# Last cross attention: exponentials and totals per half of the heads

**Profiler page.** The page is one execution under the profiler, slowest core; times in us unless marked ns, Lnnn a source line. Parts: engine busy times, 40 slices in busy tenths (PEclk is TensorE's granted clock), DMA queues, the critical chain, the costliest instruction groups (busy, mean ns, idle before and its releaser), DMA issues. The chain is left out here.

```text
span 1067.4 us, 21735 instructions
## 1 busy us (share of the span) xinstructions
PE 735.4 (69%) x7915; PEld 532.9 (50%) x7915; DVE 737.8 (69%) x2340; ACT 446.7 (42%) x855; POOL 371.9 (35%) x471
## 2 busy tenths in 40 slices
PE   4788499366665749346499967785978999972242
PEld 2565244245554636323389724522568988860121
DVE  4799658789997356655478645667434699877885
ACT  3788452143332335222023334363524554533452
POOL 3554599523334231027344400001002223231553
PEclk9999799655555869655699967996978999985555
DMA  8600000011100032011544320000000000000000
GB/s 289 226 2 2 1 1 1 0 47 55 56 8 1 2 65 34 1 43 50 157 162 149 106 75 1 1 1 1 0 2 2 2 3 3 3 2 0 10 10 20
DMA packets 23419, 42.56 MB, mean 40 GB/s; under 512 B 2658, under 2 KB 13507, under 8 KB 22580
## 3 DMA queue, kind: packets, MB, share of 16 engines
q1 hardware_dynamic: 21044, 36.50, 10.2%
q0 software_dynamic: 2272, 4.69, 1.4%
HBM read 22.56 MB, written 8.40 MB: 29 GB/s over the span
## 5 line engine op out<-in xcount | busy, mean ns | idle before, releaser
L3160 POOL TENSOR_TENSOR l3x_probs<-l3x_E,l3x_inv 128x1024 f32<-128x1024 f32 x16 | 32.3, 2018 | 149.2 <-DVE l3x_inv L3202 149.2
L2108 POOL DMA_INDIRECT moe_replies<-l1gb_inbox x39 | 37.7, 967 | 58.0 <-DVE l1gb_inbox L2257 53.4
L2208 ACT ACTIVATE l1gb_hidden<-l1gb_hidden 128x512 f32<-128x512 f32 x39 | 24.6, 631 | 76.1 <-DVE l1gb_hidden L2243 70.4
L2154 PE MATMUL l1gb_p_h<-l1gb_xT,l1gb_w_now 128*128 128x128 f32 x312 | 44.6, 288 | 7.4 <-issue 5.0
L688 POOL TENSOR_TENSOR l0x_kspread<-l0x_kT,l0x_groupmask 128x512 f32<-128x512 f32 x32 | 32.7, 1042 | 40.9 <-ACT l0x_kT L612 40.8
L971 PE MATMUL l0f_p_h<-l0f_hpad,l0f_taps 128*128 128x512 f32 x96 | 43.2, 596 | 3.4 <-DVE l0f_hpad L1033 3.4
L2154 PEld LDWEIGHTS l1gb_p_h<-l1gb_xT,l1gb_w_now 128*128 128x128 f32 x312 | 39.5, 198 | 11.6 <-issue 8.4
L2163 PE MATMUL l1gb_p_y<-params_l1w,l1gb_hidden 128*128 x312 | 41.1, 275 | 0.7 <-ACT l1gb_hidden L2208 0.7
L2243 DVE TENSOR_TENSOR l1gb_hidden<-l1gb_p_h,params_l1g 128x512 f32<-128x512 f32 x39 | 26.8, 688 | 20.3 <-issue 11.9
L3488 POOL TENSOR_TENSOR l3fb_h_a<-l3fb_h_a,l3fb_h_big 128x512 f32<-128x512 f32 x16 | 20.8, 1321 | 54.5 <-ACT l3fb_h_big L3482 54.5
L2104 POOL DMA_INDIRECT moe_slots<-l1g_rows,l1g_slot_of x32 | 34.9, 1090 | 10.0 <-issue 10.0
(11 more groups left out here) (716 smaller groups left out, 2377.4 us busy)
## 6 DMA issues: line engine op xcount, KB each, us to landing
l1gb_w_now<-params_l1w SPq DMA_DIRECT2D x39, 256.0 KB, 2.3
params_l1w<-in_l1w SPq DMA_DIRECT2D x2, 2048.0 KB, 12.3
l_toeplitz<-s4d_lags SPq DMA_DIRECT2D x64, 64.0 KB
moe_slots<-l1f_blank SPq DMA_DIRECT2D x1, 2535.0 KB, 14.2
l1gb_inbox<-moe_slots SPq DMA_DIRECT2D x9, 260.0 KB, 5.6
params_l3x<-in_l3x SPq DMA_DIRECT2D x1, 2048.0 KB, 22.4
l1g_rows<-moe_replies SPq DMA_DIRECT2D x8, 256.0 KB, 5.1
params_l2x<-in_l2x SPq DMA_DIRECT2D x1, 1028.5 KB, 16.2
```

The costliest lines, as they stand in the source:

```text
L2108: pool.indirect_dma_start(moe.replies[:, :], bass.IndirectOffsetOnAxis(inbox[:, j, D:D + 1].bitcast(I32), 0), outbox[:, j, :], None).then_ ...
L2154: last = pe.matmul(p_h[j % 2][:, k * P:(k + 1) * P], w1_now[j % AHEAD][:, k * P:(k + 1) * P], xT[j % 2][:], start=True, stop=True)
L3160: pool.tensor_tensor(Pn[:], E[:], wide(inv[:].rearrange("p a j -> p j a").unsqueeze(3), [P, J, 2, S]), ALU.mult)\
```

**Timings so far.**

- time of the profiled execution: 1069.37 us
- its span: 1067.4 us
- TensorE busy: 735.4 us (69%)
- VectorE busy: 737.8 us (69%)
- ScalarE busy: 446.7 us (42%)
- GpSimd busy: 371.9 us (35%)
- 860 to 880 us of the span: TensorE, VectorE, ScalarE, GpSimd busy: 19.93, 17.90, 11.41, 4.78 us
- granted TensorE clock from 860 to 880 us: 1.00
- the whole exponential (128 x 1024), median of 16: 1058 ns
- the whole total (128 x 1024), median of 16: 1220 ns
- VectorE waits for the exponential, 16 times: 16.1 us
- TensorE's transposes wait for VectorE's output, 5 times: 5.5 us

**Reference program.**

```python
# HEADS, DIM_HEAD = 16, 64; B, Sq, Skv = 32, 64, 64 as laid out in the kernel
q = heads(layernorm(x) @ w_q); k = heads(context @ w_k); v = heads(context @ w_v)
scores = q @ k.T * DIM_HEAD ** -0.5
x = x + softmax(scores) @ v @ w_o + b_o
```

**Modification.** The exponential and the total of each tile become two instructions each, one per set of eight heads (128 x 512). Each half of the exponential waits for its half of the shift, each half of the total for its half of the exponential. The reciprocal still waits for both totals.

```diff
                 def exps(t):
-                    act.wait_ge(shifted, 2 * t + 2)
-                    act.activation(E[:], E[:], ACT.Exp, scale=SCALE).then_inc(exp_done, 1)
+                    for a in range(2):
+                        act.wait_ge(shifted, 2 * t + a + 1)
+                        act.activation(E[:, :, a, :], E[:, :, a, :], ACT.Exp, scale=SCALE).then_inc(exp_done, 1)
...
                 def totals(t):
-                    dve.wait_ge(exp_done, t + 1)
-                    dve.tensor_reduce(total[:], E[:].rearrange("p j a k -> p a j k"), AX.X, ALU.add).then_inc(total_ready, 1)
-                    dve.wait_ge(total_ready, t + 1)
+                    for a in range(2):
+                        dve.wait_ge(exp_done, 2 * t + a + 1)
+                        dve.tensor_reduce(total[:, a, :], E[:, :, a, :], AX.X, ALU.add).then_inc(total_ready, 1)
+                    dve.wait_ge(total_ready, 2 * t + 2)
                     dve.reciprocal(inv[:], total[:]).then_inc(inv_ready, 1)
```

**Estimate beforehand.** TensorE was taken to pace the steady stretch, VectorE a few late tiles, and the softmax chain the start and last tile. About eight times 0.35 us gave 2.8 us saved, so 1067.5 us, range 1065.5 to 1069.8.

**After the run.** New time over old: 0.9947, so faster.

The changed kernel takes 1063.12 us (median of 20 runs, 1058.89 to 1070.85), against 1069.26 us for the kernel before (median of 20 runs taken with them, 1065.12 to 1074.02): a ratio of 0.9947, 95% interval 0.9929 to 0.9966. Its profiled execution took 1063.22 us, with a span of 1061.5 us.

What follows compares the result with a forecast made beforehand.

Steps and rivals of the forecast that it cites:

- the term for the first tile: First tile, on the chain to TensorE: one of eight places where the reciprocal's 0.35 us lead was counted.
- eight places: First tile, last tile, three with the long root, two behind them, others in part: 0.35 us each, about 2.8 us.
- The lead per tile: Exponential to reciprocal: first total overlaps second half's exponential, total ends at 1.96 us, not 2.31; reciprocal 0.35 us earlier.
- the first half could not start beside the second half's shift: ScalarE copies the second half of the keys until the second shift ends, so the first exponential begins no sooner.
- The term for the late tiles: Late tiles paced by VectorE, totals 10.57 us apart, and the last tile's chain: 0.35 us counted per place.
- The outcome that the prediction held likeliest: Whole kernel: time within 0.3% of before, chance 0.55; faster by over 0.3% had 0.40, slower 0.05.
- The feared cost of two instructions in place of one: VectorE's totals: two strided halves cost 0.4 us extra beyond overlap in eight places, about 1074 us; slower had chance 0.05.

**Why the prediction fell short.**

The direction was right, and so was the lead in most tiles; the sum was too small, above all in the term for the first tile. The forecast was 2.8 us: eight places at 0.35 us each, among them the first tile and the last. Measured were 5.7 us (ratio 0.9947, 0.9929 to 0.9966) and, in a second set of runs, 4.4 us (0.9959, 0.9942 to 0.9976). The main cause of the measured outcome is two gains. VectorE's chain from the exponential to the reciprocal is 0.36 us shorter per tile, and 0.75 us in the last, and by the last tile's reciprocal this has saved 3.0 us. In the first tile the same lead shortens a pause of TensorE, and the lower clock that goes with it lasts 3.4 us less; together that saves 1.7 us. Of these 4.7 us, 4.1 are left at the end of the span in both traces of the changed kernel. That lies within both intervals (3.6 to 7.6 us and 2.6 to 6.2 us); what the first measurement shows beyond it is not traced to the change.

**The lead per tile was right in all tiles but the last.** The prediction worked out that the reciprocal would come 0.35 us earlier; from the exponential's start to the reciprocal's start it went from 2.34 to 1.98 us. It also held that the first half could not start beside the second half's shift, because ScalarE copies keys until the second shift ends. So it is while keys are copied: with the exponential split and the total left whole the kernel took 1.0001 of the time before. In the last tile no keys are copied, the first half does start beside the shift, and the reciprocal comes 0.75 us earlier, not 0.35.

**The term for the late tiles was nearly right.** Taking the first tile out of the eight places leaves 2.45 us. The traces show 3.0: from the second tile's transposes to the last tile's reciprocal it was 129.4 us in the three kernels with nothing split in the late tiles and 126.4 us in the four with exponential and total split there. Most of what the forecast lacked is the last tile. With all tiles but the first split, 2.8 us were timed (0.9974, 0.9957 to 0.9991). There the span is 3.0 us shorter too; in the two traces of the changed kernel the part behind the last reciprocal is 0.6 us longer than before, and why is not shown.

**The term for the first tile was mis-sized, and this is the step that failed.** It was put at 0.35 us, as if a lead on the chain to TensorE were worth only itself there. It measured about 1.7 us: from the second tile's scores to the second tile's transposes TensorE took 15.90 us before and 14.15 after, 1.75 us less, of which 0.09 go to scores that are let go that much later. Only 0.45 us of the 1.75 is the pause, which fell from 1.50 to 1.05 us. The other 1.30 us are a clock at 1.2 GHz for 6.8 us in place of 10.2 us, in the transposes, keys and values that follow. No term of the prediction has the clock in it. In the steady stretch, from 860 to 880 us, the granted clock is 1.00; from 806 to 814 us of the kernel before it is 0.50.

**That the pause causes it was tested.** With the softmax unchanged, but TensorE transposing the identity during its two pauses of the first tile, the low stretch disappeared, the same piece, from the second tile's scores to its transposes, took 11.65 us in place of 15.90, and the kernel was 3.1 us faster (0.9971, 0.9955 to 0.9987). With the split on top of that, the piece took 11.19 us: 0.46 us, little more than the bare lead. With the first tile alone split, the piece took 14.17 us; with all but the first split, 15.93 us. No run shortened the pause by 0.45 us without the split, and none filled one pause alone, so the exact step from 10.2 to 6.8 us is seen in every trace (three against three) but its rule is not shown.

The Trainium skill, on its page "TensorE: Matmul & The Clock Gate", section "What's actually happening", says that a gate lets through either half or all of the array's clock, depending on how busy the engine was of late. This trace agrees: windows of 2 us in which the clock does not change read 0.50 or 1.00, and the low stretch begins during the first tile's pauses.

**The range was too narrow for the scatter.** With 4.1 us in place of 2.8 the forecast would have been about 1066.2 us, which is still inside the range. So the mis-sized terms alone do not explain why the time fell below it. The forecast was counted from 1070.35 us, the median of 3 runs of the kernel before; the 20 runs taken with the changed kernel gave 1069.26, and 4.1 us from there is about 1065.2, just below the range. The last 2 us down to 1063.12 are not traced. The range allowed 4.3 us in all, while single runs of the kernel before lay between 1065.12 and 1074.02 us. One such source is visible: an earlier low stretch, as the stage begins, lasted differently in two executions of the same changed kernel (the first tile's scores took 1.16 us in one and 1.99 in the other). The profiled spans differ by 5.9 us, of which 1.73 were already there as the second tile's scores began; in the second trace of the changed kernel those scores began 0.51 us later than before. That part is scatter. The outcome that the prediction held likeliest, a time within 0.3% of the one before, did not come.

The feared cost of two instructions in place of one, 0.4 us per tile on VectorE, was small: two half totals take 1.28 us against 1.22, two half exponentials 1.15 against 1.06.

**What to carry to other kernels.**

Price a small lead by stage, and look at the granted clock where the pipeline fills, not only where it is steady: at a pause of TensorE, 0.45 us bought 1.75, because the lower clock behind it ended 3.4 us sooner. Where an engine waits for a whole result that is made in one instruction, halves are worth the part of the second half that the first half's consumer can cover, and only if the next engine in line is free then: here a copy ahead of the exponential took away the overlap with the shift in all tiles but the last, which has no such copy. A few spare transposes in a pause tell quickly whether the clock is what a stage pays for.

**What the runs showed of the hardware that was not expected.**

Two pauses of 2.00 and 1.50 us, 1.16 us of scores apart, left TensorE at 1.2 GHz for 10.2 us from within the second pause on, although from the pause's end on it was busy nearly all of the time (2.00 of 2.00 us in each window from 808 to 816 us). A pause of 1.05 us in place of 1.50 made it 6.8 us, to within 0.1 us in each of three executions. With 0.75 and 0.48 us left of the two pauses, the clock did not fall.
